# The last expert stage reordered: shared sums first, expert rows scattered home, one pass for turning and logits

## The edit

Turning and logits: one matmul pass per token tile against a matrix that holds the identity and the gate weights gives the token rows and the eight logits together (264 columns for the first half of the features, 136 for the second). A row in the sorted buffer is now 266 words: the features, the logits, the token's place and the code of its first expert. Another 20 DMAs in the first stage clear the new buffers.

The base of all 32 token tiles is computed before the expert tiles, and VectorE copies it over the residual in SBUF. The squares of the shared expert move from GpSimd to ScalarE. Both waves' 64 scatters are issued by GpSimd before anything else. During the expert tiles VectorE works out destination rows (four small operations per pair), and GpSimd scatters every result tile to rows ordered by token (two indirect DMAs per pair); the gathers are gone. SyncE reads each token tile's two copies with one direct DMA, the first wave's during the second wave's expert tiles, and no longer stores results.

```diff
+                def home(v, n):
+                    j = v * WTILES + n
+                    if n == 0:
+                        for q in range(4):
+                            sp.wait_ge(y_spread[q], FETCHED + 2 * 16 * (v + 1) * HALF // 4)
+                    if j >= AHEAD_HOME:
+                        sp.wait_ge(*g["comb"].done(0, j - AHEAD_HOME + 1))
+                    sp.dma_start(pair[:, n], back[v][n + 1]).then_inc(y_home[j % 4], 16)
...
-                for u in range(TWO + 1):
+                for u in range(FIRST_STORE + WTILES):
                     if u + 3 < TWO:
                         fetch(u + 3)
-                    if u >= 1:
-                        keep(u - 1)
...
+                    if 0 <= u - FIRST_LOAD < WTILES:
+                        home(0, u - FIRST_LOAD)
+                    if 0 <= u - FIRST_STORE < WTILES:
+                        store(u - FIRST_STORE)
+                early = AHEAD_HOME
+                for n in range(early):
+                    home(1, n)
+                for n in range(WTILES):
+                    store(WTILES + n)
+                    if n + early < WTILES:
+                        home(1, n + early)
...
+                def spread(u):
+                    pool.wait_ge(*g["dest"].done(0, u + 1))
+                    pool.wait_ge(*g["yout"].done(0, u + 1))
+                    for a in range(2):
+                        pool.indirect_dma_start(yp[u // HALF][:, :], bass.IndirectOffsetOnAxis(ap=dest[u % 8][:, a:a + 1], axis=0),
+                                                yo[u % 4][:, a, :], None).then_inc(y_spread[u % 4], 16)
...
+                for n in range(WTILES):
+                    scatter(0, n)
+                AHEAD_OF_TILES = WTILES
+                for n in range(AHEAD_OF_TILES):
+                    scatter(1, n)
+                for u in range(TWO):
+                    spread(u)
...
-                        for k in range(KD):
-                            ins = pe.transpose(core.bank(b % 3)[:, (2 * a + k) * P:(2 * a + k + 1) * P], Y[:, k, tok(2 * b + a)], eye)
+                        dst, t = core.bank(2 * (b % 2) + a), tok(2 * b + a)
+                        pe.matmul(dst[:, 0:2 * P + E], Y[:, 0, t], turn[0], start=True, stop=False, skip_group_check=True)
+                        ins = pe.matmul(dst[:, P:2 * P + E], Y[:, 1, t], turn[1], start=False, stop=True, skip_group_check=True)
...
                 pe.wait_ge(*g["ytok"].done(0, PAIRS))
-                pe.wait_ge(*g["ups"].done(0, GROUPS * KD))
+                for j in range(NTOK):
+                    base(j)
+                pe.wait_ge(*g["kept"].done(0, NTOK))
...
+                def address(u):
+                    v, q = divmod(u, HALF)
+                    dve.wait_ge(xin_in[u % 4], STAGED + 16 * (u // 4 + 1))
+                    code, place_of = xin[u % 4][:, :, ROW - 1], xin[u % 4][:, :, ROW - 2]
+                    g["other"].mark(dve.tensor_tensor(away[u % 2], code, tabf[v][:, 2 * q:2 * q + 2], ALU.not_equal), 0)
+                    g["other"](dve, dve.scalar_tensor_tensor(spare[u % 2], place_of, 0.0, dump[:, 2 * q:2 * q + 2], ALU.is_equal, ALU.mult), 0)
+                    g["other"](dve, dve.scalar_tensor_tensor(away[u % 2], away[u % 2], float(SLOT), place_of, ALU.mult, ALU.add), 0)
+                    g["dest"].mark(dve.tensor_tensor(dest[u % 8], away[u % 2], spare[u % 2], ALU.add), 0)
```

More of the change, by code:

```diff
@@ L90, in constants @@
     idx = np.broadcast_to(np.arange(40).astype(np.float32), (P, 40))
+    place = (P * (np.arange(WTILES)[None] + 1) + p[:, None]).astype(np.float32)
     pair = np.zeros((P, 2 * E - 2), np.float32)
     pair[:, E - 2:E] = half
-    return np.ascontiguousarray(np.concatenate([eye, ones, head, lhead, half, seg, *dup, e8, vals, upper, steps, idx, pair], 1))
+    return np.ascontiguousarray(np.concatenate([eye, ones, head, lhead, half, seg, *dup, e8, vals, upper, steps, idx, pair, place], 1))
+WAVES = 2
+NTOK = T // P
+WTILES = NTOK // WAVES
+STILES = 2 * WTILES + E
+ROW, SLOT = 2 * P + E + 2, P * (WTILES + 1)
 CONST_AT = {}
 _at = 0
-for _name, _n in (("eye", P), ("ones", P), ("head", HH), ("lhead", LHH), ("half", 2), ("seg", GT), ("dup", BT * P), ("e8", 32 * E), ("vals", 8), ("upper", P), ("steps", 16), ("idx", 40), ("pair", 2 * E - 2)):
+for _name, _n in (("eye", P), ("ones", P), ("head", HH), ("lhead", LHH), ("half", 2), ("seg", GT), ("dup", BT * P), ("e8", 32 * E), ("vals", 8), ("upper", P), ("steps", 16), ("idx", 40), ("pair", 2 * E - 2), ("place", WTILES)):
     CONST_AT[_name] = (_at, _n)
@@ L101, with turner @@
 CONST_COLS = _at
+def turner(gate):
+    eye = np.eye(P, dtype=np.float32)
+    return np.concatenate([eye, gate[:, 0:E], np.zeros((P, P), np.float32), gate[:, E:2 * E], eye], 1)
 def layout(i):
@@ L188, in __init__ @@
         self.xs = [nc.dram_tensor(f"xs{v}", (STILES * P, D), F32, kind="Internal").ap() for v in range(WAVES)]
+        self.xp = [nc.dram_tensor(f"xp{v}", (STILES * P, ROW), F32, kind="Internal").ap() for v in range(WAVES)]
+        self.yp = [nc.dram_tensor(f"yp{v}", (2 * SLOT + STILES * P, D), F32, kind="Internal").ap() for v in range(WAVES)]
         self.ys = [nc.dram_tensor(f"ys{v}", (STILES * P, D), F32, kind="Internal").ap() for v in range(WAVES)]
@@ L309 @@
 W_GRU = R3
-W_EXP1 = WA
+W_EXP1 = WA + 320
 def const(core, name, *shape):
@@ L2868, in stage_experts1 @@
         W1e, W2e = ([W_EXP1 + h * KD * N * D + k * N * D for k in range(KD)] for h in range(2))
-        gate = core.at(W_EXP1 + 2 * KD * N * D, KD, E)
         lb = core.at(CONSTQ, E)
         Y, X4 = core.at(R1, KD, T), core.at(X4T, KD, T)
-        ytok = core.at(R3, NTOK, D)
-        pair = core.at(R3, WTILES, 2, D)
-        w = W_EXP1 + 2 * KD * N * D + 16
+        ytok = core.at(R3, NTOK, ROW)
+        pair = core.at(R3, WTILES, 2, KD, P)
+        w = W_EXP1 + 2 * KD * N * D
+        turn = [core.at(w, P + E + P), core.at(w + 2 * P + E, E + P)]
+        w += 3 * P + 2 * E
         hid0 = [core.at(w + K1 * t, KD, GT) for t in range(GROUPS)]
         w += GROUPS * K1
[L2877 to L2882, removed]
+        at = R1
+        xin = [core.at(at + 2 * ROW * i, 2, ROW) for i in range(4)]
+        at += 8 * ROW
+        xT = [core.at(at + 512 * i, 2, KD, P) for i in range(2)]
+        hid = [core.at(at + 1024 + 512 * i, 2, D) for i in range(2)]
+        hT = [core.at(at + 2048 + 512 * i, 2, KD, P) for i in range(2)]
+        yo = [core.at(at + 3072 + 512 * i, 2, D) for i in range(4)]
+        assert at + 5120 <= R2 and R3 + NTOK * ROW <= W_EXP1
+        acc = [core.at(w + D * i, KD, P) for i in range(4)]
+        w += 4 * D
         M = WTILES * E
         small = lambda i, *shape: core.at(w + M * i, *shape)
-        sel, sg, one, sec, cnt, w2, both, wt, tmp = (small(i, WTILES, E) for i in range(9))
-        cum, pm = small(9, E, WTILES), small(10, E, WTILES)
-        w += 11 * M
+        sel, one, sec, cnt, w2, both, wt, tmp = (small(i, WTILES, E) for i in range(8))
+        sg = [small(8 + v, WTILES, E) for v in range(WAVES)]
+        cum, pm = small(10, E, WTILES), small(11, E, WTILES)
+        w += 12 * M
         m1, ws = core.at(w, WTILES), core.at(w + 16, WTILES)
@@ L2892, in stage_experts1 @@
         tabw = core.at(w + 232, STILES, E)
-        tabf = core.at(w + 232 + STILES * E, STILES)
-        w += 232 + STILES * E + STILES
+        w += 232 + STILES * E
+        tabf = [core.at(w + STILES * v, STILES) for v in range(WAVES)]
+        w += STILES * WAVES
         wsel = [core.at(w + 32 * v, 2, WTILES) for v in range(WAVES)]
         w += 32 * WAVES
-        assert w <= core.COLS
+        away = [core.at(w + 2 * i, 2) for i in range(2)]
+        spare = [core.at(w + 4 + 2 * i, 2) for i in range(2)]
+        dump = core.at(w + 8, STILES)
+        assert w + 8 + STILES <= core.COLS
         posu = [core.words[:, 32 * v:32 * v + 32] for v in range(WAVES)]
         table = [core.words[:, 64 + STILES * v:64 + STILES * (v + 1)] for v in range(WAVES)]
+        dest = [core.words[:, 144 + 2 * i:146 + 2 * i] for i in range(8)]
         eye, ones, upper = const(core, "eye"), const(core, "ones"), const(core, "upper")
         steps, idx = const(core, "steps"), const(core, "idx")
-        rows = core.dram["out"].rearrange("(n p) d -> n p d", p=P)
-        xs, ys = core.xs, core.ys
-        wave = lambda v: slice(M * v, M * (v + 1))
+        codes, place = idx[:, 1:1 + E], const(core, "place")
+        rows = core.dram["out"].rearrange("(n p) (k c) -> n p k c", p=P, k=KD)
+        xp, yp = core.xp, core.yp
+        back = [a[0:2 * SLOT, :].rearrange("(c n p) (k q) -> n p c k q", c=2, p=P, k=KD) for a in yp]
         tok = lambda j: slice(j * P, (j + 1) * P)
+        wave = lambda v: slice(v * WTILES, (v + 1) * WTILES)
         with nc.Block() as block:
@@ L2909, in _, with store @@
             def _(sp):
-                two = lambda a, u: a[u // HALF][u % HALF * 2 * P:(u % HALF + 1) * 2 * P, :].rearrange("(a p) d -> p a d", p=P)
                 def fetch(u):
```

(146 more changed lines are left out.)

32 lines of the change are left out of this document (15 added, 17 removed).

## What the kernel has to compute

```python
def _L1_ffn_ref(x, gate_w, lb_bias, w1, w2, cfc, cproj):
    logits = jnp.einsum('btd,ed->bte', x, gate_w)
    _, idx = jax.lax.top_k(logits + lb_bias, K)          # K = 2 of E = 8
    sel_logits = jnp.take_along_axis(logits, idx, axis=-1)
    w = jax.nn.sigmoid(sel_logits)
    w = w / (jnp.sum(w, axis=-1, keepdims=True) + 1e-06)
    ...
    hidden = jnp.square(jax.nn.relu(jnp.einsum('nd,ehd->neh', xf, w1)))
    expert_out = jnp.einsum('neh,edh->ned', hidden, w2)
    moe_out = jnp.einsum('ned,ne->nd', expert_out, we).reshape(Bx, Tx, Dx)
    sh = jnp.square(jax.nn.relu(jnp.einsum('btd,hd->bth', x, cfc)))
    shared = jnp.einsum('bth,dh->btd', sh, cproj)
    return moe_out + shared
x = x + _L1_ffn_ref(_L1_cond2_ref(x, ...), ...)
```

## Where the time went without the edit

| | |
|---|---|
| median time | 2604.57 us |
| the profiled execution's own time | 2599.81 us |
| its span | 2598.0 us |
| TensorE busy | 2255.4 us (87%) |
| VectorE busy | 1414.4 us (54%) |
| ScalarE busy | 1043.9 us (40%) |
| GpSimd busy | 977.7 us (38%) |
| hardware DMA queue | 99.99 MB, 11.8% of 16 engines |
| software DMA queue (indirect) | 33.57 MB, 4.1% |

### Its profile

How to read it: one execution, slowest core, us unless ns; L and a number is a source line. 1 busy time by engine, 2 the same in 40 slices (tenths; PEclk the granted TensorE clock), 3 DMA queues, 4 the chain that set the end, 5 groups by cost and what they waited for, 6 DMA issues and landing times. The chain is left out here.

```text
span 2598.0 us, 36475 instructions
## 1 busy us (share of the span) xinstructions
PE 2255.4 (87%) x11774; PEld 1507.6 (58%) x11774; DVE 1414.4 (54%) x3514; ACT 1043.9 (40%) x2545; POOL 977.7 (38%) x932
## 2 busy tenths in 40 slices
PE   6999989989972899984799887999998998997997
PEld 3555543336761566652466554556567777776876
DVE  3445478765255888885678826565512222242225
ACT  3333344432211566664455434455433333332330
POOL 3534533423664555552466621211100000038134
PEclk9999999999995999996799998999999999988998
DMA  5300000003783000001000001000101000014455
GB/s 196 125 0 0 0 1 0 0 0 132 254 285 98 1 1 0 0 0 62 17 17 17 1 19 33 17 17 25 37 1 74 0 0 0 0 49 154 132 165 150
DMA packets 85449, 135.02 MB, mean 52 GB/s; under 512 B 9170, under 2 KB 70867, under 8 KB 84179
## 3 DMA queue, kind: packets, MB, share of 16 engines
q1 hardware_dynamic: 73042, 99.99, 11.8%
q0 software_dynamic: 12288, 33.57, 4.1%
HBM read 76.77 MB, written 56.75 MB: 51 GB/s over the span
## 5 line engine op out<-in xcount | busy, mean ns | idle before, releaser
L2790 PEld LDWEIGHTS ps<-sb 128*128 128x128 f32 x1536 | 186.4, 191 | 54.6 <-DVE sb L2848 43.4
L2790 PE MATMUL ps<-sb 128*128 128x64 f32 x1536 | 191.8, 275 | 25.9 <-DVE sb L2848 24.1
L359 POOL TENSOR_TENSOR sb<-sb 128x512 f32<-128x512 f32 x128 | 129.0, 1043 | 164.1 <-ACT sb L631 141.8
L2762 POOL COPY sb<-sb 128x512 f32 x16 | 9.8, 610 | 360.9 <-DVE sb L2848 360.9
L1704 POOL TENSOR_TENSOR sb<-sb 128x512 f32<-128x512 f32 x128 | 129.5, 1043 | 6.8 <-ACT sb L1822 6.8
L2774 PE MATMUL ps<-sb 128*128 (+1 forms) x408 | 121.5, 404 | 2.4 <-PEq L2745 2.4
L2086 PE MATMUL ps<-sb 128*128 128x512 f32 x256 | 117.8, 615 | 6.1 <-DVE sb L2278 3.7
L2507 PE MATMUL ps<-sb 128*128 128x256 f32 x512 | 113.6, 381 | 6.2 <-ACT sb L2552 6.2
L2502 PE MATMUL ps<-sb 128*128 128x512 f32 x256 | 113.6, 598 | 4.8 <-ACT sb L2552 2.9
L2095 PE MATMUL ps<-sb 128*128 128x256 f32 x512 | 113.0, 382 | 0.8 <-ACT sb L2145 0.8
L2507 PEld LDWEIGHTS ps<-sb 128*128 128x128 f32 x512 | 96.2, 190 | 25.4 <-ACT sb L2552 12.8
(11 more groups left out here) (466 smaller groups left out, 5566.4 us busy)
## 6 DMA issues: line engine op xcount, KB each, us to landing
sb<-xs SPq DMA_DIRECT2D x80, 256.0 KB, 3.9
ys<-sb SPq DMA_DIRECT2D x80, 256.0 KB, 2.8
xs<-sb SPq DMA_DIRECT2D x20, 512.0 KB, 15.1
sb<-gates SPq DMA_DIRECT2D x32, 256.0 KB, 4.8
sb<-w_exp SPq DMA_DIRECT2D x1, 4616.0 KB, 15.1
sb<-x SPq DMA_DIRECT2D x8, 512.0 KB, 3.9
xr<-sb SPq DMA_DIRECT2D x32, 128.0 KB, 2.9
sb<-xr SPq DMA_DIRECT2D x8, 512.0 KB, 4.5
```

The lines of the kernel that those rows point to most:

```text
L359: ins = pool.tensor_tensor(self.kb[j % 2][:, m, b, :, :], bc(keys(m, b), 1, HH), bc(const(self.core, "head"), 2, NS), ALU.mult)
L2790: ins = pe.matmul(gate(i, n)[:, m, :], W[n][:, KD + k, m * P:(m + 1) * P], x[:, k, :], start=False, stop=(k == KD - 1), skip_group_check=True)
```

## Measured

The kernel now needs 0.87% less time.

The changed kernel takes 2582.98 us (median of four runs, 2579.58 to 2585.76) against 2605.07 us for the kernel before in the same rounds (four runs, the three of the 2604.57 us above and one more). The ratio is 0.9913, with a 95% interval of 0.9895 to 0.9931, so 22 us less, where 8 us less had been forecast.

A forecast was written before the change was run, and what follows sets the result against it. The prediction took the last stage as the bound: expert tiles start 20 us later, tiles run 15 us shorter, tail 13 us shorter, sum minus 8 us. It forecast 2596.5 us, range 2584 to 2609.

The forecast's parts named there:

- the expert tiles start 20 us later: Start of the last stage: with all 32 bases ahead, tiles start near 2371 instead of 2351, plus 20 us.
- the tiles run 15 us shorter: Expert tiles: fetches three pairs ahead and warm TensorE give 4.34 us a pair, about 179 us, minus 15.
- the end behind them is 13 us shorter: Tail after the expert tiles: about 40 us where it was 53 us, minus 13.
- 1.5 us a token tile: Tail: estimated pace of the 16 token tiles after the first row is home.
- 8 us to finish: Tail: store and end after the 16 token tiles, 8 us.
- 35 us of bases: Start of the last stage: all 32 bases ahead of the expert tiles, 1.08 us each, 35 us.
- 8 saved by the one pass: Start: logits and turns in one pass, 21 us, some 24 with low clock, so about 8 us less.
- 10 of idling: Start: TensorE idled some 10 us before the expert tiles, waiting for the scatters.
- the low clock at the stage's beginning: Start: low clock raises the one pass from 21 us to some 24 us.
- bases until 2562.5, then gathers set the pace: Tail before the change: 16 bases until 2562.5 at 1.08 us each, then 32 gathers, 1.25 us each, until 2588.9.
- The first term: Tail: last copy and scatter landing about 6 us, then the first row home about 4 us.
- The strongest way to slower: Four direct reads beside stores sustain only 2.3 us a tile, loop costs 8 us more: 2617 us; slower given 0.17.

## Review

### Why the prediction was wrong in size and right in kind

The prediction had three terms for the last stage and forecast 8 us less: the expert tiles start 20 us later because all 32 base sums stand ahead of them; the tiles run 15 us shorter; the end behind them is 13 us shorter. The profiles show +18.5, -19.9 and -20.1 us. All three have the forecast sign; the two gains were under-sized, by 5 and by 7 us, and that is the miss (the measured change is 22 us less). The steps that failed: the tiles were put 5.4 us above TensorE's own work and came out within 1 us of it; the end was given 1.5 us a token tile and 8 us to finish, and took 1.17 and 2.2 us. The main cause of the outcome: in the tiles 19.9 us of waiting and slow restarts go, in the end 20.1 us, mainly because one direct read per token tile replaces two gathers on GpSimd, and TensorE pays 18.5 us for it at the start.

**The start.** The forecast of 20 us later held to 1.5 us, though its own terms, 35 us of bases less 8 saved by the one pass less 10 of idling, make 17 and 3 us of the 20 have no source. Measured, the bases took 34.8 us, the one pass saved 9.6 (22.6 us to the shared expert's first matmul, for 32.2), and TensorE's wait ahead of the tiles fell from 8.0 to 1.4 us, which makes 18.6. The one pass cost 0.68 us a tile (0.67 estimated). The prediction allowed for the low clock at the stage's beginning, and that did not come. The windows view of the kernel before, then of the changed one, shows it:

```profile
2284.00:2288.00 4.00, 4.00 (x27) 4.00 (x26) 0.00 (x0) 0.00 (x0) 0.00 (x0) 0.67 0.00 0
2288.00:2292.00 4.00, 4.00 (x21) 4.00 (x20) 0.00 (x0) 0.00 (x0) 0.00 (x0) 0.50 0.00 0
```

```profile
2284.00:2288.00 4.00, 3.62 (x22) 3.30 (x22) 0.42 (x2) 2.61 (x4) 0.35 (x2) 1.00 0.02 4
2288.00:2292.00 4.00, 4.00 (x26) 3.61 (x25) 0.00 (x0) 1.78 (x3) 0.00 (x0) 1.00 0.00 0
```

The seventh number is the granted clock: 0.50 of full speed, the lower level of 1.2 GHz, while TensorE did the logits as 8-column matmuls, and 1.00 (2.4 GHz) while it did them inside wide ones.

Was it needed to put the bases ahead? Behind the tiles of the kernel before they cost nothing. The prediction read the chain as "bases until 2562.5, then gathers set the pace"; the trace of GpSimd's gathers (L2962; ns, then first and last start) says otherwise:

```profile
L2962 POOL DMA_INDIRECT sb<-ys,words x32: 940/946/1205, 2548.9 to 2588.9; - x32
```

The second wave's 32 gathers run from 2548.9 us with 1.29 us from one to the next ((2588.9 - 2548.9) / 31), and the bases lay under them. With only the bases moved ahead in the kernel before (and the squares on ScalarE) the end stayed at 53.6 us (53.0 without the move), the tiles started 28 us later, and the kernel took 2624.07 us against 2599.71 us with the squares alone moved. So the bases' new place is a pure cost until the gathers are gone as well. In the changed kernel, moving 16 of the 32 back behind the tiles took 13.0 us from the start and gave 11.0 us back within the tiles (2581.25 us, within error of the change): GpSimd issues all 64 token scatters, 1.26 us each, before the first result, and tiles that start earlier run out of result buffers. With only half of the second wave scattered ahead as well, the kernel took 2574.52 us, ratio 0.9864 to the kernel before. So having all scatters ahead of the first row home costs nothing in the changed kernel only because the bases make the tiles late.

**The tiles.** The prediction named the cause, a fetch issued behind the store of a fresh result, and put the new kernel's tiles at 179 us, 5.4 us above 40 times its own 4.34. The tiles took 174.0 us, against TensorE's own 173 us (4.33 us a pair where nothing waits); VectorE's four small operations and GpSimd's two scatters a pair cost nothing there. The waits in the kernel before, of TensorE for fetched rows (L3035, the turn) and for VectorE's multiply (L3054, the second turn), and of SyncE for a fresh result (L2921, the store), were (us in total, times, longest):

```profile
PE ps L3035 <- DMA sb<-xs: 16.4, 14, 8.0
PE ps L3054 <- DVE sb L3186: 3.3, 1, 3.3
...
SPq L2921 <- DVE sb L3192: 158.4, 40, 17.5
```

and in its chain the same steps come again and again: layer 2 (L3063), VectorE's copy of the result (L3192), the store's issue, the fetch and the turn it lets go:

```profile
2377.00 1.74 PE ps L3063 x8
2378.76 0.70 DVE sb L3192
2379.48 0.36 SPq L2921
2379.89 3.64 DMA sb<-xs
2383.57 0.66 PE ps L3035 x4
```

The longest wait for rows, 8.0 us, lies ahead of the first tile; the other 13, 8.4 us together, are among the tiles. SyncE stood 158.4 of 194 us waiting for a result before it could store it, and the next fetch stood behind the store. In the changed kernel TensorE waits once, 1.4 us, just ahead of the first tile, for the last base kept:

```profile
PE ps L3078 <- DVE sb L3233: 1.4, 1, 1.4
```

Two single edits to the kernel before show the two causes apart. Storing results three pairs later, and nothing else, ended the 13 waits and took the tiles from 193.9 to 181.9 us (2592.02 us, ratio 0.9931). Moving only the squares from GpSimd to ScalarE took them to 187.0 us (2599.71 us, ratio 0.997). Together 12.0 + 6.9 = 18.9 us, and the change took 19.9. The second cause was not in the prediction: it called the slow first tiles cold, but a VectorE multiply there took 4.88 us, its likes 0.69 us, because GpSimd was squaring. The Trainium skill, "SBUF — State Buffer", "Who interferes with whom", says that a VectorE instruction with two SBUF inputs contends with a GpSimd instruction that reads SBUF. The traces agree: 4.88 us with the squares beside it, at most 0.754 us without. The cold start is there too, and smaller: behind the 8.0 us wait the granted clock was 0.50, and the first 16 matmuls took 5.5 us to the next group's start, for 3.2 us in the changed kernel at 1.00.

**The end.** The prediction gave it about 40 us: 10 until the first row is home, 16 tiles at 1.5 us, and 8 for store and finish, terms that add to 42. It took 32.7 us: 11.8 until the first read has landed (2545.7 to 2557.5), 18.7 for the 16 tiles (1.17 us each), 2.2 to finish. The first term was short by 2 us, the pace was 0.3 us a tile too slow, 5 us for the 16, and the finish was mis-sized most, 8 us for 2.2. In the kernel before 5.3 us pass between the last addition and the end of the span, also with late stores and with moved squares, and 2.2 us in the changed kernel. The views put 2.9 to 3.3 us of SyncE's waiting at the closing of the stage in the kernels with gathers and 0.2 us in the others; what the stage's closing waits for, the profile doesn't say, and that GpSimd's late DMAs hold it is only argued.

The gain itself is that of a pace: a token tile needed two indirect gathers on GpSimd, 2.6 us, and needs now one direct read, four in flight, 1.17 us. No run changed the gathers alone; that they set the end is read from their unbroken row and from the end that stayed at 53.6 us when the bases left it. With two reads in flight the end grew to 44.1 us and the time to 2587.54 us; a read then landed in 2.8 instead of 3.9 us, at a DMA share of 0.62 instead of 0.89, so the depth bears on the pace, and a read is slower when more of them are in flight. The strongest way to slower that the prediction named, 2.3 us a tile, did not come even with two in flight (one turn of the two reads took 4.2 us, which is 2.1 us a tile).

### What to carry to other kernels

Where one queue issues both prefetches and stores, a store that waits for a fresh result holds back every prefetch behind it; let the store lag until its result is surely there, a change of three lines that was worth 12 us in the tiles here. Work that TensorE does while another engine sets the pace is free where it stands, so look at when the pacing engine's own instructions began, not at which row the chain of waits shows. A reordering shifts several floors at once: with the bases moved back 13 us came off the start and 11 us were given back, until the scatters were reordered too.

### What the runs showed of the hardware

- A VectorE multiply of two SBUF tiles, 0.69 us by itself, took 4.88 us when it started among GpSimd's back-to-back multiplies of 1.88 us each: it ended half a microsecond after the last of three that it met, and so was held for more than the one instruction in progress. In the kernel with late stores, which still has the squares, it took 4.67 us.
- In a stretch of 8-column f32 matmuls the granted clock fell to 0.50, though TensorE was busy in all of it, in all four kernels that have it; with the same logits inside 264- and 136-column matmuls it stayed at 1.00 in all four that have those.
- A direct read of 256 KB issued by SyncE landed in 2.8 us (median) with two in flight and in 3.9 us with four, beside 128 KB stores, at DMA shares of 0.62 and 0.89.
